# Graph layer on one core: another order of the same ScalarE and VectorE work in the edge stage

## The chip, the cores and the metric

The kernel runs on one core of one Trainium2 chip. The metric is the device time of one execution in microseconds (us); the kernel before was run three times. The engines of the core are called PE (TensorE; PEld is its weight load), ACT (ScalarE), DVE (VectorE), POOL (GpSimd) and SP (SyncE). Each has one queue and takes its instructions in order; between engines, order is made by semaphores alone.

## The reference

One step of a gated graph layer over N = 50000 nodes with D = 256 features and E = 25000 edges. `iw` and `ow` are the two edge weights; the column mean and variance are taken over all nodes.

```python
h0 = maximum(layernorm(x, axis=-1), 0)                    # per row
h  = (h0 - mean(h0, 0)) * rsqrt(var(h0, 0) + eps) * gamma + beta
feat_in, feat_out = h @ W_in + b_in, h @ W_out + b_out
a_in  = segment_sum(feat_in[src]  * iw[:, None], dst, N)
a_out = segment_sum(feat_out[dst] * ow[:, None], src, N)
xi = concatenate((a_in, a_out), 1) @ W_x2i + b_x2i        # -> i_i, i_n
hh = h @ W_h2h                                            # -> h_i, h_n
gate, new = sigmoid(i_i + h_i), tanh(i_n + h_n)
out = x + new + gate * (h - new)
```

The kernel multiplies W_in with the upper half of W_x2i, and W_out with the lower half, once (M, 256 x 512 each). An edge then adds a weighted row of h0, times M, to a row of the pre-gate table of its target node.

## The kernel before

The program has three stages. The first reads x in groups of 512 rows, finds row and column statistics, and clears the pre-gate table in HBM. The third reads x and the pre-gate table, adds the node's own product and makes the output. The change lies in the second, the edge stage, and both other stages are left as they are.

The edge stage takes the edges in 196 tiles of 128. Each tile has two directions, IN and OUT. `over_tiles` (L287) writes the first eight and the last eight tiles out one by one and runs a loop of four tiles a turn between them; four iterations ahead of tile 0 (`AHEAD`, L280) fill the pipeline with what is there. Each engine has a function `tile(t, turn, b)` that writes out, by hand, the order of its work for iteration t; its steps belong to tiles from t - 1 to t + 7. Buffers are kept for four tiles (`SLOTS`). `before(engine, sem, step, lag)` (L47) waits until the use of a buffer `lag` steps ago is over.

A tile goes this way through the engines (the iteration in which a step is done stands in brackets, for tile T).

- POOL gathers the 128 source rows of x for each direction into `xg` by an indirect DMA (L444; iteration T - 7) and adds the 128 finished rows to the pre-gate table by another, with addition in the DMA (L458; iteration T). Its program is written out tile by tile: scatter IN, gather IN, scatter OUT, gather OUT. A scatter waits for the row numbers (`rows_u_ready`), for the rows (`pre_in_saved` or `pre_out_saved`), and until the scatter of the same direction one tile before has landed. A gather waits for the relu of four tiles before (`g_ready`).
- DVE finds the row statistics of what was gathered: `spread_of` (L800, e_stats) and `variance` (L806, e_mv) [T - 4]. ACT takes the root, `deviation` (L576, e_std) [T - 4]. DVE makes scale and offset from it, `e_factor` (L814, e_r) and `e_offset` (L818, e_b) [T - 3]. ACT applies them with `relu` (L580, g), one instruction a direction [T - 3].
- DVE compares node numbers in `merges` (L822) [T - 3]: which edges of the tile share a target. The result `merge` carries the edge weights; `carry` and `cross` say which rows go on to the next tile or from IN to OUT; the row numbers are finished in `name_dummies`, `move_rows` (L855) and `name_rows` (L861, rows_u) [T].
- PE multiplies g with merge (`merge_rows`, `sum_weights`) [T - 2], which gives the transposed, merged rows in PSUM. ACT rounds them to a high part (`split_g`, L593, gT_hi) and DVE makes the low part (`split_g`, L779, gT_lo) [T - 2]. The sums of the weights go the same way (`split_s`: L588 on ACT, s_hi; L793 on DVE, s4) [T - 2].
- PE multiplies the rows with M in three products of high and low parts (`project`, L1042) [T]. It first adds the rows that the OUT half of the tile before hands on (`add_carry`, L1057; needs `out_lo` of T - 1), and to the OUT half what the IN half hands on (`add_cross`, L1065; needs `in_lo` of T). For this, each result is rounded by ACT (`split_in` in_hi L559, `split_out` out_hi L569), its low part made by DVE (in_lo L785, out_lo L790), and the whole saved by ACT (`save_in` L564, `save_out` L574) for the scatter.

So each iteration holds two round trips PE, ACT, DVE, PE: one over in_hi and in_lo, one over out_hi and out_lo. PE's order in iteration t is: `project` IN, `merge_rows` IN and `sum_weights` of t + 2, `add_carry`, `project` OUT, `merge_rows` OUT of t + 2, `add_cross`, `spread_indices` of t + 4.

Ahead of the tiles, ACT saves three constants (`save_constants`) and DVE corrects them (`constant`, L772), right behind its first prologue iteration:

```python
            tile(-AHEAD, -1, 0)
            link(constant(IN))
            link(constant(OUT))
            constant(2).then_inc(spare_used, 1)
```

The step from statistics to offset has one wait in each of its functions:

```python
            def e_factor(t, b):
                dve.wait_ge(estd_ready, t + 1)
...
            def e_offset(t, b):
                dve.wait_ge(erstd_ready, t + 1)
```

Of the kernel before, what the change touches and what calls it, by code (L numbers as in the profile page):

```python
# [31 lines left out]
ACT = mybir.ActivationFunctionType  # L32
# [3 lines left out]
SLOTS = 4  # L36
GATE_SETS = 3
IN, OUT = 0, 1


def value(engine, n):


    return n if isinstance(n, int) else engine.to_reg(n)


def before(engine, sem, step, lag, per=1):  # L47


    if not (isinstance(step, int) and step < lag):  # L50
        engine.wait_ge(sem, (step - lag + 1) * per)


def build(nc, x, src, dst, w_in_edge, w_out_edge, gamma, beta, W_in, b_in, W_out, b_out, W_x2i, b_x2i, W_h2h, out):
# [39 lines left out]
    with ctx:  # L94
        def sb(name, shape, dt=F32):
            return ctx.enter_context(nc.sbuf_tensor(name, shape, dt))
# [57 lines left out]
        g = sb("g", [P, SLOTS, 2, D])  # L154
# [3 lines left out]
        e_r = sb("e_r", [P, SLOTS, 2])  # L158
        e_b = sb("e_b", [P, SLOTS, 2])
# [29 lines left out]
        xg = [[pres_flat[:, GATHERED + (d * SLOTS + b) * D:GATHERED + (d * SLOTS + b + 1) * D] for b in range(SLOTS)] for d in range(2)]  # L189
# [24 lines left out]
        def sems(names):  # L214
            return [sem(name) for name in names.split()]
# [20 lines left out]
        estats_ready, evar_ready, estd_ready, erstd_ready, eln_ready, g_ready = sems(  # L236
            "estats_ready evar_ready estd_ready erstd_ready eln_ready g_ready")
        merge_ready, dups_ready, kept_ready, rows_f_ready, cross_ready, carry_ready, to_dummy_ready, moved_ready, rows_u_ready = sems(
            "merge_ready dups_ready kept_ready rows_f_ready cross_ready carry_ready to_dummy_ready moved_ready rows_u_ready")
        gT_ready, gT_hi_ready, gT_lo_ready = sems("gT_ready gT_hi_ready gT_lo_ready")  # L240
# [56 lines left out]
        def is_tile(t):  # L297
            return not isinstance(t, int) or 0 <= t < TILES
# [206 lines left out]
        def _(act):  # L505
# [50 lines left out]
            def split_in(t, b):  # L556
                act.wait_ge(pre_in_ready, t + 1)
                before(act, pre_out_ready, t, 2)
                nc.scalar.copy(in_hi[:, b % 2, :], pre_ps[IN][b % 2][:, :]).then_inc(in_hi_ready, 1)  # L559

            def save_in(t, b):
                act.wait_ge(in_lo_ready, t + 1)
                before(act, scattered[IN], t, SLOTS, 16)
                nc.scalar.copy(pre_new[IN][b][:, :], pre_ps[IN][b % 2][:, :]).then_inc(pre_in_saved, 1)  # L564

            def split_out(t, b):
                act.wait_ge(pre_out_ready, t + 1)
                before(act, pre_in_ready, t + 1, 2)
                nc.scalar.copy(out_hi[:, b % 2, :], pre_ps[OUT][b % 2][:, :]).then_inc(out_hi_ready, 1)  # L569

            def save_out(t, b):
                act.wait_ge(out_lo_ready, t + 1)
                before(act, scattered[OUT], t, SLOTS, 16)
                nc.scalar.copy(pre_new[OUT][b][:, :], pre_ps[OUT][b % 2][:, :]).then_inc(pre_out_saved, 1)  # L574

            def deviation(t, b):  # L576
                act.wait_ge(evar_ready, t + 1)
                nc.scalar.activation(e_std[:, b, :], e_mv[:, b, :, 1], ACT.Sqrt, bias=eps_col[:]).then_inc(estd_ready, 1)

            def relu(t, b):  # L580
                act.wait_ge(eln_ready, t + 1)
                before(act, gT_ready, t, SLOTS)
                for d in range(2):
                    ins = nc.scalar.activation(g[:, b, d, :], xg[d][b], ACT.Relu,  # L584
                                               bias=e_b[:, b, d:d + 1], scale=e_r[:, b, d:d + 1])
                ins.then_inc(g_ready, 1)

            def split_s(t, b):  # L588
                act.wait_ge(s_ready, t + 1)
                before(act, s4_ready, t, 2)  # L590
                nc.scalar.copy(s_hi[:, b % 2], s_ps).then_inc(s_hi_ready, 1)  # L591

            def split_g(t, b):  # L593
                act.wait_ge(gT_ready, t + 1)
                before(act, pre_out_ready, t, SLOTS)
                nc.scalar.copy(gT_hi[:, b], gT_ps[b % 2]).then_inc(gT_hi_ready, 1)  # L596

            def tile(t, turn, b):
                if is_tile(t - 1):
                    save_out(t - 1, (b - 1) % SLOTS)  # L600
                if is_tile(t + 3):
                    relu(t + 3, (b + 3) % SLOTS)
                if is_tile(t + 2):
                    split_s(t + 2, (b + 2) % SLOTS)
                if is_tile(t):
                    split_in(t, b)
                    save_in(t, b)
                if is_tile(t + 4):
                    deviation(t + 4, b)
                if is_tile(t + 2):  # L610
                    split_g(t + 2, (b + 2) % SLOTS)
                if is_tile(t):
                    split_out(t, b)
# [36 lines left out]
        def _(dve):  # L650
# [92 lines left out]
            def stage(t, b):  # L743
                v.tensor_copy(cols[:, b, :], edge_cols[:, bass.ds(t, 1), :].rearrange("p a k -> p (a k)")).then_inc(cols_ready, 1)
            stage(0, 0)

            for c in range(KC):
                ins = v.bn_aggr(bn_mv[:, c, :], col_stats[:, c].rearrange("p g s -> p (g s)"))
# [7 lines left out]
            for c in range(KC):  # L756
# [3 lines left out]
                ins = v.tensor_scalar(rep[:, 1, c, :], ones[:], bn_C[:, c:c + 1], None, ALU.mult)  # L760
# [27 lines left out]
            def split_out(t, b):  # L788
                dve.wait_ge(out_hi_ready, t + 1)
                v.tensor_tensor(out_lo[:, b % 2, :], pre_ps[OUT][b % 2][:, :], out_hi[:, b % 2, :].bitcast(F32),  # L790
                                ALU.subtract).then_inc(out_lo_ready, 1)

            def split_s(t, b):  # L793

                dve.wait_ge(s_hi_ready, t + 1)
                before(dve, pre_out_ready, t, SLOTS)
                v.scalar_tensor_tensor(s4[0:4, b].rearrange("p d r -> p (d r)"), s_hi[:, b % 2].bitcast(F32), row_masks[0:4, 1:2],
                                       s_ps, ALU.mult, ALU.add).then_inc(s4_ready, 1)
# [7 lines left out]
            def variance(t, b):  # L806
                done = value(dve, t + 1)
                dve.wait_ge(pool_const, 1)
                dve.wait_ge(estats_ready, done)
                for d in range(2):  # L810
                    ins = v.bn_aggr(e_mv[:, b, d, :], e_stats[:, b, d, :])  # L811
                ins.then_inc(evar_ready, 1)

            def e_factor(t, b):  # L814
                dve.wait_ge(estd_ready, t + 1)
                v.reciprocal(e_r[:, b, :], e_std[:, b, :]).then_inc(erstd_ready, 1)

            def e_offset(t, b):  # L818
                dve.wait_ge(erstd_ready, t + 1)
                v.scalar_tensor_tensor(e_b[:, b, :], e_mv[:, b, :, 0], -1.0, e_r[:, b, :], ALU.mult, ALU.mult).then_inc(eln_ready, 1)  # L820
# [34 lines left out]
            def move_rows(t, b):  # L855
                dve.wait_ge(to_dummy_ready, t + 1)
                dve.wait_ge(cross_ready, t + 1)
                dve.wait_ge(carry_ready, min(t + 1, TILES - 1) if isinstance(t, int) else t + 1)
                v.scalar_tensor_tensor(moved[:, b, :], taken[:, b, :], 0.0, to_dummy[:, b, :], ALU.is_gt, ALU.mult).then_inc(moved_ready, 1)  # L859

            def name_rows(t, b):  # L861
                for d in range(2):
                    before(dve, scattered[d], t, SLOTS, 16)
                dve.wait_ge(moved_ready, t + 1)
                v.tensor_tensor(rows_u[:, b, :], moved[:, b, :], rows_f[:, b, :], ALU.add).then_inc(rows_u_ready, 1)

            def tile(t, turn, b):
                if is_tile(t + 3):
                    e_factor(t + 3, (b + 3) % SLOTS)
                if is_tile(t - 1):  # L870
                    split_out(t - 1, (b - 1) % SLOTS)
                if is_tile(t + 3):
                    e_offset(t + 3, (b + 3) % SLOTS)
                    merges(t + 3, (b + 3) % SLOTS)
                if is_tile(t + 5):
                    stage(t + 5, (b + 5) % SLOTS)
                if is_tile(t):
                    name_dummies(t, b)
                    split_in(t, b)
                    move_rows(t, b)  # L880
                if is_tile(t + 2):
                    split_s(t + 2, (b + 2) % SLOTS)
                if is_tile(t + 4):
                    spread_of(t + 4, turn + 1, b)
                if is_tile(t):
                    name_rows(t, b)
                if is_tile(t + 4):
                    variance(t + 4, b)
                if is_tile(t + 2):
                    split_g(t + 2, (b + 2) % SLOTS)  # L890
            tile(-AHEAD, -1, 0)
# [254 lines left out]
```

## Time and profile before

| | us |
|---|---|
| median of 3 runs | 2520.37 (2517.18 to 2520.85) |
| profiled execution | 2520.93 |
| its span | 2519.2 |
| PE, PEld busy | 2202.0, 1675.7 |
| DVE busy | 2131.4 |
| ACT busy | 1548.2 |
| POOL busy | 1804.4 |

The page of the profile gives busy time by engine, the span in 40 slices, DMA queues, the chain of work that ended last, and the costliest groups of instructions. The slices show three stretches: up to some 415 us (DMA near full), the edge stage from about 462 to 1775 us (DVE at 8 tenths, POOL at 7, PE at 9 in each slice), and the third stage (DVE and POOL at 9). In a timeline a bracket behind a row says how long the engine had stood idle before it and what ended that; a row without bracket followed its predecessor closely, or overlapped it. Starts of short DVE instructions are closer together than they are long, since they overlap. "issue" stands where the profile shows nothing that was waited for.

### The profile page before, as it was taken

To read this page: it belongs to the slowest core of one execution; us is meant where nothing else is said; L and a number is where in the kernel's file an instruction comes from. 1 tells how busy PE (TensorE), PEld (TensorE's weight loads), DVE (VectorE), ACT (ScalarE), POOL (GpSimd) and SP (SyncE) were. 2 spreads that over 40 slices of the span, in tenths; PEclk is the share of its full clock that TensorE was granted. 3 is DMA by queue.
4 is the path that set the end of the run, shared out by engine and by line. 5 is a ranking of instruction groups with operands and counts; after the bars stand their busy time and mean duration, and the time that the engine had idled before them with its cause. 6 is when DMAs were issued, how large, how long until landed. Compare 5 with 4: busy or idle time off the path is not lost.

```text
span 2519.2 us, 43529 instructions
## 1 busy us (share of the span) xinstructions
PE 2202.0 (87%) x10237; PEld 1675.7 (67%) x10237; DVE 2131.4 (85%) x7509; ACT 1548.2 (61%) x3058; POOL 1804.4 (72%) x1496
## 2 busy tenths in 40 slices
PE   3555555899999999999999999999999999999998
PEld 1444343666766676667667666767788888878886
DVE  3888887888888888888888888887799999999998
ACT  1666654566666666666666666666666666666665
POOL 3111111677777777777777777776899999999999
PEclk9555555999999999999999999999999999999999
DMA  8999994577777777777777777777778787787776
GB/s 333 397 397 400 397 399 183 121 116 117 116 119 116 118 118 115 117 118 117 117 116 117 118 116 118 118 115 104 222 280 286 274 284 278 277 285 273 282 282 222
DMA packets 147618, 516.21 MB, mean 205 GB/s; under 512 B 20844, under 2 KB 21624, under 8 KB 122616
## 3 DMA queue, kind: packets, MB, share of 16 engines
q0 software_dynamic: 90336, 259.32, 49.1%
q1 hardware_dynamic: 57240, 256.43, 28.5%
q8 instruction: 14, 0.23, 0.0%
q14 instruction: 28, 0.23, 0.0%
HBM read 258.68 MB, written 256.98 MB: 205 GB/s over the span
## 4 chain that ended last, share of the span: by engine, by line
DVE 25%; issue 21%; ACT 21%; POOL 20%; DMA 9%; PE 2%; DVEq 1%; ACTq 1%; SPq 1%; POOLq 0%
POOL hs L476 9%; POOL hs L481 9%; ACT g L584 8%; DMA xs<-in_x 8%; DVE e_stats L803 6%; DVE out_lo L790 4%; ACT gT_hi L596 4%; DVE gT_lo L781 4%; ACT in_hi L559 4%; DVE ln_stats L722 2%; DVE e_mv L811 2%; ACT hs L512 2%; ACT s_hi L591 2%; POOL g L487 2%; DVE moved L859 1%
## 5 line engine op out<-in xcount | busy, mean ns | idle before, releaser
L458 POOL DMA_INDIRECT pre_gates<-pres,rows_u x392 | 620.1, 1582 | 210.8 <-issue 139.3
L444 POOL DMA_INDIRECT pres<-in_x,gather_cols x392 | 385.4, 983 | 168.3 <-issue 62.7
L512 ACT ACTIVATE hs<-xs,ln_b,ln_r 128x256 f32<-128x256 f32 (+1 forms) x782 | 416.1, 592 | 69.3 <-DMA xs<-in_x 69.1
L991 PE MATMUL psum<-ident,hs 128*128 128x128 f32 (+1 forms) x782 | 191.3, 426 | 186.1 <-ACT hs L512 185.9
L1023 PE MATMUL psum<-M_hi,gT_hi 128*128 128x512 f32 x784 | 326.3, 416 | 0.0
L1023 PE MATMUL psum<-Wh_hi,gT_hi 128*128 128x512 f32 (+1 forms) x782 | 310.9, 398 | 0.0
L1025 PE MATMUL psum<-M_hi,gT_lo 128*128 128x512 f32 x784 | 310.7, 396 | 0.0
L1024 PE MATMUL psum<-Wh_lo,gT_hi 128*128 128x512 f32 (+1 forms) x782 | 309.0, 395 | 0.0
L1024 PE MATMUL psum<-M_lo,gT_hi 128*128 128x512 f32 x784 | 308.8, 394 | 0.0
L1025 PE MATMUL psum<-Wh_hi,gT_lo 128*128 128x512 f32 (+1 forms) x782 | 307.7, 393 | 0.0
L991 PEld LDWEIGHTS psum<-ident,hs 128*128 128x128 f32 (+1 forms) x782 | 153.1, 223 | 224.7 <-issue 157.9
L434 POOL DMA_DIRECT2D pre_gates<-pres x94 | 50.0, 532 | 323.6 <-DMA pre_gates<-pres 323.6
L781 DVE TENSOR_TENSOR gT_lo<-psum,gT_hi 128x512 fp32r<-128x512 f32 x196 | 135.5, 691 | 163.7 <-ACT gT_hi L596 163.7
L1034 PEld LDWEIGHTS psum<-merge,g 128*128 128x128 f32 x1568 | 236.7, 191 | 37.4 <-issue 1.3
L476 POOL TENSOR_TENSOR hs<-hs,A_rows 128x512 f32<-128x512 f32 x196 | 254.0, 1296 | 3.8 <-PE psum L1104 3.8
L481 POOL TENSOR_TENSOR hs<-hs,C_rows 128x512 f32<-128x512 f32 x196 | 253.3, 1292 | 0.3
L487 POOL TENSOR_TENSOR g<-hs,xs 128x512 f32<-128x512 f32 x196 | 252.2, 1287 | 1.1 <-DVE hs L933 1.1
L912 DVE TENSOR_TENSOR psum<-psum,pres 128x1024 f32<-128x1024 f32 x196 | 239.7, 1223 | 9.5 <-DMA pres<-pre_gates 8.5
L1034 PE MATMUL psum<-merge,g 128*128 128x128 f32 x1568 | 239.7, 275 | 0.0
L574 ACT COPY pres<-psum 128x512 f32<-128x512 f32 x196 | 115.0, 587 | 185.5 <-DVE out_lo L790 181.5
L584 ACT ACTIVATE g<-pres,e_b,e_r 128x256 f32<-128x256 f32 x392 | 214.3, 596 | 2.9 <-DVE e_b L820 2.9
L564 ACT COPY pres<-psum 128x512 f32<-128x512 f32 x196 | 115.0, 587 | 162.2 <-DVE in_lo L785 148.2
(148 smaller groups left out, 5376.5 us busy)
## 6 DMA issues: line engine op xcount, KB each, us to landing
pre_gates<-pres POOLq DMA_DIRECT2D x98, 1024.0 KB, 7.7
xs<-in_x SPq DMA_DIRECT2D x194, 512.0 KB, 5.0
pres<-pre_gates SPq DMA_DIRECT2D x97, 1024.0 KB, 6.9
out<-g SPq DMA_DIRECT2D x97, 512.0 KB, 4.8
pres<-in_x,gather_cols POOLq DMA_INDIRECT x392, 3.6
pre_gates<-pres,rows_u POOLq DMA_INDIRECT x392, 4.8
Wx<-in_L_gnn_W_x2i POOLq DMA_DIRECT2D x2, 512.0 KB, 8.5
xs<-in_x SPq DMA_DIRECT2D x2, 336.0 KB, 4.3
```

What stands on the lines that cost most here:

```text
L444: nc.gpsimd.indirect_dma_start(out=xg[d][t % SLOTS], out_offset=None, in_=x, in_offset=bass.IndirectOffsetOnAxis(ap=gather_cols[:, t, d:d ...
L458: nc.gpsimd.indirect_dma_start(out=pre, out_offset=bass.IndirectOffsetOnAxis(ap=rows_u[:, t % SLOTS, d:d + 1], axis=0), in_=pre_new[d][t % ...
L476: nc.gpsimd.tensor_tensor(h, h, A_rows[0:p.parts, 0:p.rows, :], ALU.mult).then_inc(bn_scaled, 1)
L481: nc.gpsimd.tensor_tensor(h, h, C_rows[0:p.parts, 0:p.rows, :], ALU.add).then_inc(bn_h_ready, 1)
L487: nc.gpsimd.tensor_tensor(results[p.slot % 2][0:p.parts, p.j0:p.j1, :], hs[0:p.parts, p.slot, p.j0:p.j1, :], xs[0:p.parts, p.slot, p.j0:p. ...
L512: ins = nc.scalar.activation(hs[0:n_p, b, j, :], xs[0:n_p, b, j, :], ACT.Relu, bias=ln_b[0:n_p, bass.ds(group, 1), j], scale=ln_r[0:n_p, b ...
L584: ins = nc.scalar.activation(g[:, b, d, :], xg[d][b], ACT.Relu, bias=e_b[:, b, d:d + 1], scale=e_r[:, b, d:d + 1])
L991: ins = transpose(hT_ps1[b][c][:, j * n_p:(j + 1) * n_p], hs[0:n_p, b, j, c * P:(c + 1) * P], ident[0:n_p, 0:n_p])
L1023: mm(to, left_hi, right_hi, start=first, stop=False)
L1024: mm(to, left_hi, right_lo, start=False, stop=False)
L1025: return mm(to, left_lo, right_hi, start=False, stop=last)
L1034: ins = mm(gT_ps[b % 2][:, d, c, :], g[:, b, d, c * P:(c + 1) * P], merge[:, b, d, :], start=True, stop=True)
```

## The change

The same instructions are issued, in another order, on ACT and DVE. On ACT, `relu` is given a direction, and its IN half goes to the head of the iteration, ahead of `save_out`; the OUT half stays where it was. On DVE, `e_factor` and `e_offset` of a tile are done one iteration sooner, for tile t + 4, directly behind `variance`; they stood around `split_out`. `split_s` goes from behind `move_rows` to ahead of `name_dummies` and `split_in`; `move_rows` goes behind `spread_of`; and `name_rows`, which stood ahead of `variance`, now stands between `e_factor` and `e_offset`. PE, POOL and SP keep their programs.

```diff
--- before.py
+++ after.py
@@ -577,13 +577,13 @@
                 act.wait_ge(evar_ready, t + 1)
                 nc.scalar.activation(e_std[:, b, :], e_mv[:, b, :, 1], ACT.Sqrt, bias=eps_col[:]).then_inc(estd_ready, 1)
 
-            def relu(t, b):
-                act.wait_ge(eln_ready, t + 1)
-                before(act, gT_ready, t, SLOTS)
-                for d in range(2):
-                    ins = nc.scalar.activation(g[:, b, d, :], xg[d][b], ACT.Relu,
-                                               bias=e_b[:, b, d:d + 1], scale=e_r[:, b, d:d + 1])
-                ins.then_inc(g_ready, 1)
+            def relu(t, b, d):
+                if d == IN:
+                    act.wait_ge(eln_ready, t + 1)
+                    before(act, gT_ready, t, SLOTS)
+                ins = nc.scalar.activation(g[:, b, d, :], xg[d][b], ACT.Relu, bias=e_b[:, b, d:d + 1], scale=e_r[:, b, d:d + 1])
+                if d == OUT:
+                    ins.then_inc(g_ready, 1)
 
             def split_s(t, b):
                 act.wait_ge(s_ready, t + 1)
@@ -596,10 +596,12 @@
                 nc.scalar.copy(gT_hi[:, b], gT_ps[b % 2]).then_inc(gT_hi_ready, 1)
 
             def tile(t, turn, b):
+                if is_tile(t + 3):
+                    relu(t + 3, (b + 3) % SLOTS, IN)
                 if is_tile(t - 1):
                     save_out(t - 1, (b - 1) % SLOTS)
                 if is_tile(t + 3):
-                    relu(t + 3, (b + 3) % SLOTS)
+                    relu(t + 3, (b + 3) % SLOTS, OUT)
                 if is_tile(t + 2):
                     split_s(t + 2, (b + 2) % SLOTS)
                 if is_tile(t):
@@ -865,27 +867,28 @@
                 v.tensor_tensor(rows_u[:, b, :], moved[:, b, :], rows_f[:, b, :], ALU.add).then_inc(rows_u_ready, 1)
 
             def tile(t, turn, b):
-                if is_tile(t + 3):
-                    e_factor(t + 3, (b + 3) % SLOTS)
                 if is_tile(t - 1):
                     split_out(t - 1, (b - 1) % SLOTS)
                 if is_tile(t + 3):
-                    e_offset(t + 3, (b + 3) % SLOTS)
                     merges(t + 3, (b + 3) % SLOTS)
                 if is_tile(t + 5):
                     stage(t + 5, (b + 5) % SLOTS)
+                if is_tile(t + 2):
+                    split_s(t + 2, (b + 2) % SLOTS)
                 if is_tile(t):
                     name_dummies(t, b)
                     split_in(t, b)
-                    move_rows(t, b)
-                if is_tile(t + 2):
-                    split_s(t + 2, (b + 2) % SLOTS)
                 if is_tile(t + 4):
                     spread_of(t + 4, turn + 1, b)
                 if is_tile(t):
+                    move_rows(t, b)
+                if is_tile(t + 4):
+                    variance(t + 4, b)
+                    e_factor(t + 4, b)
+                if is_tile(t):
                     name_rows(t, b)
                 if is_tile(t + 4):
-                    variance(t + 4, b)
+                    e_offset(t + 4, b)
                 if is_tile(t + 2):
                     split_g(t + 2, (b + 2) % SLOTS)
             tile(-AHEAD, -1, 0)
```

## Rows read from the trace of the kernel before

**Rows 1.** Windows: from:to us, length, busy PE PEld DVE ACT POOL, clock, DMA.
```profile
600.00:1700.00 1100.00, 1044.54 (x4910) 767.71 (x4909) 917.13 (x4419) 677.69 (x1473) 839.40 (x655) 1.00 0.74 117
1760.00:1780.00 20.00, 16.56 (x62) 12.02 (x62) 5.15 (x14) 10.05 (x19) 14.00 (x11) 0.83 0.70 93
```

**Rows 2.** Waits, 600 to 1700 us: who for whom, us in total, times, longest.
```profile
DVE gT_lo L781 <- ACT gT_hi L596: 136.2, 163, 0.8
```

**Rows 3.** Timeline of DVE, one tile: start, us, line, operation, idle before.
```profile
1006.97 0.25 DVE L811 BATCH_NORM_AGGREGATE e_mv<-e_stats 128x2 f32<-128x6 f32 x2
...
1008.05 0.69 DVE L781 TENSOR_TENSOR gT_lo<-psum,gT_hi 128x512 fp32r<-128x512 f32 x1 [0.83 <-ACT gT_hi L596]
1008.66 0.15 DVE L816 RECIPROCAL e_r<-e_std 128x2 f32<-128x2 f32 x1
1008.73 0.67 DVE L790 TENSOR_TENSOR out_lo<-psum,out_hi 128x512 fp32r<-128x512 f32 x1
1009.32 0.15 DVE L820 SCALAR_TENSOR_TENSOR e_b<-e_mv,e_r 128x2 f32<-128x2 f32 x1
1009.38 0.15 DVE L827 TENSOR_TENSOR shift<-dummy_rows,cols 128x2 f32<-128x2 f32 x1
...
1011.39 0.15 DVE L853 TENSOR_TENSOR to_dummy<-dummy_rows,rows_f 128x2 f32<-128x2 f32 x1
1011.76 0.69 DVE L785 TENSOR_TENSOR in_lo<-psum,in_hi 128x512 fp32r<-128x512 f32 x1 [0.22 <-ACT in_hi L559]
...
1013.49 0.13 DVE L865 TENSOR_TENSOR rows_u<-moved,rows_f 128x2 uint32<-128x2 f32 x1
1013.67 0.25 DVE L811 BATCH_NORM_AGGREGATE e_mv<-e_stats 128x2 f32<-128x6 f32 x2
```

**Rows 4.** Timeline of ACT, the same tile.
```profile
1007.91 0.59 ACT L569 CAST out_hi<-psum 128x512 fp32r<-128x512 f32 x1
1009.43 0.59 ACT L574 COPY pres<-psum 128x512 f32<-128x512 f32 x1 [0.93 <-DVE out_lo L790]
1009.91 1.09 ACT L584 ACTIVATE g<-pres,e_b,e_r 128x256 f32<-128x256 f32 x2
...
1011.16 0.57 ACT L559 CAST in_hi<-psum 128x512 fp32r<-128x512 f32 x1
```

**Rows 5.** Timeline of PE, the same tile.
```profile
1009.54 0.47 PE L1062 MATMUL psum<-out_hi,carry 128*128 128x512 f32 x1 [0.17 <-DVE out_lo L790]
...
1012.51 0.50 PE L1069 MATMUL psum<-in_hi,cross 128*128 128x512 f32 x1 [0.19 <-DVE in_lo L785]
```

**Rows 6.** Timeline of POOL, rows of the whole edge stage.
```profile
476.62 1.58 POOL L458 DMA_INDIRECT pre_gates<-pres,rows_u  x1 [0.30 <-issue]
...
489.33 1.58 POOL L458 DMA_INDIRECT pre_gates<-pres,rows_u  x1 [0.31 <-issue]
...
577.72 1.59 POOL L458 DMA_INDIRECT pre_gates<-pres,rows_u  x1 [0.99 <-issue]
...
1717.76 1.58 POOL L458 DMA_INDIRECT pre_gates<-pres,rows_u  x1 [1.51 <-issue]
...
1733.66 1.58 POOL L458 DMA_INDIRECT pre_gates<-pres,rows_u  x1 [0.30 <-DVE rows_u L865]
...
1765.02 1.55 POOL L458 DMA_INDIRECT pre_gates<-pres,rows_u  x1 [1.72 <-DMA pre_gates<-pres,rows_u]
...
1770.64 1.55 POOL L458 DMA_INDIRECT pre_gates<-pres,rows_u  x1 [1.79 <-DMA pre_gates<-pres,rows_u]
```

**Rows 7.** Timeline of DVE, the prologue.
```profile
442.64 0.47 DVE L775 TENSOR_SCALAR xs<-const,row_masks 4x512 f32<-4x512 f32 x1 [1.41 <-ACT const L545]
...
443.82 0.17 DVE L816 RECIPROCAL e_r<-e_std 128x2 f32<-128x2 f32 x1
444.02 0.16 DVE L820 SCALAR_TENSOR_TENSOR e_b<-e_mv,e_r 128x2 f32<-128x2 f32 x1
```

**Rows 8.** Timeline of ACT, the prologue.
```profile
443.50 0.29 ACT L578 ACTIVATE e_std<-e_mv,eps_col 128x2 f32<-128x2 f32 x1
```

## The prediction

> **What bounds the kernel now.** I read the stages first, by busy time. From 600 to 1700 us the edge stage is uniform: PE issues 4910 matmuls in 1100 us, 30 to a tile, so one tile takes 6.72 us; the clock is full, yet PE, DVE and POOL are busy for 0.95, 0.83 and 0.76 of it [rows 1]. No engine is full, so a loop of waits sets the pace. The waits name it: DVE stands 0.83 us before gT_lo, for ACT's gT_hi, 163 times, that is in every tile [rows 2]. The rows of one tile show the loop. On DVE, e_mv starts at 1006.97 and takes 0.25; then nothing until gT_lo at 1008.05 (ACT makes e_std, 0.03 after e_mv ends, and gT_hi meanwhile); then e_r, out_lo, e_b, shift; from shift at 1009.38 to to_dummy at 1011.39 DVE never rests; 0.22 of rest before in_lo, which waits for ACT's in_hi; the next e_mv starts at 1013.67, 6.70 later [rows 3]. On ACT, out_hi ends at 1008.50, ACT rests 0.93 until out_lo exists, saves out, runs both relus and s_hi, and starts in_hi only at 1011.16 [rows 4]. PE rests only 0.17 and 0.19 us per tile, before the first product with out_lo and the first with in_lo [rows 5], so it needs at most 6.70 - 0.36 = 6.34 us per tile (an upper bound: its late weight loads are in it). POOL issues two scatters and two gathers per tile. When it has a backlog it takes 12.71 us for the two tiles from 476.62 to 489.33, 6.355 per tile, with 0.30 before each issue [rows 6]; that is a floor under any gain.
>
> **The change part by part.** No instruction is added or removed; every queue is in order, so only places count.
>
> ACT: relu of the IN half moves ahead of save_out. Its scale and offset now come a tile earlier, so it needs nothing late and fits the 0.93 of rest: each relu takes half of 1.09 [rows 4]. in_hi moves up by about 0.55, from 1011.16 to some 1010.6. If that cover failed, the relu would delay save_out by at most 0.55, and nothing on the loop reads that.
>
> DVE, the loop. (a) e_factor and e_offset go from around out_lo to behind variance, into the 0.83 us rest. e_std is ready 0.33 after e_mv ends (0.03, and 0.29 for the same operation in the prologue [rows 8]); e_r then, e_b 0.20 later (444.02 against 443.82 in the prologue, where e_b waits for e_r alone [rows 7]), done 0.33 + 0.20 + 0.16 = 0.69 after e_mv, before 0.83. Out of the loop go the steps gT_lo to out_lo less gT_lo's own (1008.66 to 1008.73: 0.07) and e_b to shift (0.06) [rows 3]. (b) name_rows goes into the same rest: a slot of 0.07, taken like e_r's. rows_u is later by about 0.9 within the tile. (c) s_hi's correction goes ahead of in_lo and move_rows behind e_stats: their slots stay in the loop. But in_lo now starts about 0.39 later in DVE's row, while in_hi is 0.55 earlier, so the rest before in_lo goes: 1011.39 to 1011.76 less a slot of 0.07 is 0.30. New loop: 6.70 - 0.30 - 0.07 - 0.06 - 0.07 = 6.20 us per tile. What waits behind the new e_r wait: rows_u and through it POOL's scatter, e_b, gT_lo. gT_lo waits longer anyway.
>
> PE: its at most 6.34 lies near 6.20; without the late weight loads it is less. It would not be the first to bind, because POOL is: 6.355 and, in 11 tiles, 17 apart, a longer stand. The first shows 0.99 instead of 0.30, the last 1.51, where 0.30 to 0.66 is usual [rows 6]: 0.69 to 1.21 extra, and I take 1.0. Mean 6.355 + 1.0 / 17 = 6.41 us per tile. So half of the loop's 0.50 is taken back by POOL.
>
> **The sum.** Gathers end with tile 188. From the IN scatter of tile 2 (476.62) to that of tile 189 (1733.66) is 1257.0 us for 187 tiles. New: 187 x 6.355 + 11 x 1.0 = 1199.4, a gain of 57.6. Tail: the last six tiles take 1733.66 to 1770.64, 37.0 us; the last of them is 5.62, where one scatter waits for the one before to land [rows 6]. With a backlog all six go so: 33.7, a gain of 3.3 (bounds 0 and 3.3). Prologue, a loss: DVE's e_r of tile 0 now stands ahead of the three constants and waits for ACT's e_std at 443.50 [rows 8]. Before, the constants were done by then. One takes 442.64 to about 443.82, 1.18 us [rows 7]; three are 3.5, all of it ahead of the first merges. rows_u of tile 0 is 0.9 later, and three shorter tiles give back about 0.6: 3.8 us (bounds 0, if other work hides it, and 7, if PE starts later on a low clock). Net 57.6 + 3.3 - 3.8 = 57.1. The profiled execution is 2520.93 us (span 2519.2, 1.7 around it), 0.56 above the median of the three runs: 2520.9 - 57.1 = 2463.8, say 2464 us.
>
> **A rule weighed.** The issues of POOL are no faster and hardly slower beside a busy DVE: a scatter takes 1.58 us in the stage, where DVE is busy 0.83, and 1.55 in the tail [rows 6], where DVE is busy for 5.15 of 20 us [rows 1]. That is 0.03 an issue. The Trainium skill (SBUF — State Buffer, "Who interferes with whom") says that GpSimd and VectorE share a port pair as an exclusive lock, so that a VectorE operation in a two-port mode keeps GpSimd from writing descriptors; a DVE packed more densely would then slow POOL. By the rows, four issues at 0.03 times the rise in density (6.72 / 6.41) are under 0.01 us per tile, 1 us in all.
>
> **The rivals.**
> (A) Forecast: the loop falls to 6.20 and POOL's issue pace of 6.41 binds. 2464 us, itself 2456 to 2474. Chance 0.60.
> (B) The loop shrinks, but stops above POOL's pace, by a wait I priced too low: s_hi too late for its earlier place, e_b running past 0.83, or PE's 6.34 with its stands shifted elsewhere. Each 0.1 us above 6.41 costs 187 x 0.1 = 18.7 us. At 6.55: 2464 + 26 = 2490. For it: PE's bound is close. Against it: gT_lo has 0.14 in hand. Chance 0.22.
> (C) No change, since the loop that I drew is not the one that turns: for instance POOL's backlog makes gathers late, and DVE's e_stats waits for them instead. Gathers run seven tiles ahead, which speaks against it. 2520. Chance 0.06.
> (D) Slower: POOL's issues lengthen beside the denser DVE. Place: every scatter and gather, 4 x 187 = 748 issues, now on the path. Price: 7.5 us for each 0.01 us of an issue. It decides from (6.72 - 6.41) / 4 = 0.08 an issue; by one small DVE operation of 0.15 (the length of to_dummy [rows 3]) in every second issue, 0.075 on average, it is even, and in every issue it is 2464 + 112 = 2576. Against it: the 0.03 above, and that POOL held 6.355 in the stage itself. The Trainium skill's rule above (SBUF — State Buffer) would have it so. Chance 0.08.
> (E) POOL goes faster than 6.355, and the loop's 6.20 shows: 187 x 0.52 = 97 us, less the prologue, about 2427. No row has POOL so fast. Chance 0.04.
>
> **How the numbers follow.** Within 0.2% (5 us) counts as no change, about what a measurement of this kernel can tell from none. Faster: A, B and E, 0.86; same: C, 0.06; slower: D, 0.08. The range that holds 8 in 10 takes A with its bounds (no long stands and no prologue loss on one side, 7 us of prologue and no gain in the tail on the other) and most of B: 2454 to 2492 us.
>
> **What would show it.** Right, if the profile after shows POOL's issues 0.30 apart through nearly all of the stage, a period near 6.41, DVE's rest before gT_lo shrunk to about 0.1 to 0.2 with e_r, rows_u and e_b in it, and later in the stage DVE or ACT standing for POOL (e_stats for a gather), with the first scatter 3 to 4 us later than now. Wrong, if POOL still rests between issues while the period is above 6.45 (B: read what DVE stands for), if POOL's scatter issues take over 1.65 us (D), or if the period is 6.7 (C).

## The result and the profile after

The changed kernel takes 2451.13 us (median of 4 runs, 2449.12 to 2458.42), the kernel before beside it 2520.61 (4 runs, 2517.18 to 2528.21). The ratio is 0.9733, 95% interval 0.9712 to 0.9755: faster, by 67 us of the 2520. The forecast was 2464, 57 us; the time measured lies 3 us below the low end of its range. Taken again beside the last experiments, the changed kernel took 2459.1 us (kernel before: 2523.9), inside the range; the ratio, 0.9748 [0.973, 0.9766], is a gain of 64 us. So the 3 us lie within what the two measurements differ by, while a gain above 57 shows in both. The profiled execution of the changed kernel is 2449.6 us, its span 2448.0.

Lines of the changed kernel are up to 3 higher than before (ACT's by none, DVE's by 2, PE's by 3). First the busy time of 600 to 1700 us, in the order of columns of [rows 1]:

```profile
600.00:1700.00 1100.00, 1087.14 (x5178) 810.96 (x5177) 990.39 (x4593) 718.42 (x1551) 878.01 (x683) 1.00 0.79 123
```

DVE's share rose from 0.83 to 0.90, POOL's from 0.76 to 0.80. The waits of the same stretch (who for whom, us in total, times, longest):

```profile
ACT pres L564 <- DVE in_lo L787: 221.3, 170, 1.4
POOL pre_gates L458 <- issue: 103.1, 333, 0.7
...
DVE e_r L818 <- ACT e_std L578: 61.3, 169, 0.4
...
DVE e_stats L805 <- DMA pres<-in_x,gather_cols: 9.0, 32, 1.2
```

The wait of gT_lo for gT_hi [rows 2] is gone. DVE now stands before e_r in every tile, where its list of a tile reaches ACT's e_std, and before e_stats for a gather in 32 of 172 tiles, 9.0 us in all by this view. The row of POOL's scatters names no data that they wait for: 333 stands of 0.31 us on average, two to a tile, which is the usual 0.30 between two issues. One tile on DVE (start, duration, line, operation, idle before), to be held against [rows 3]:

```profile
1006.47 0.68 DVE L792 TENSOR_TENSOR out_lo<-psum,out_hi 128x512 fp32r<-128x512 f32 x1
1007.07 0.15 DVE L829 TENSOR_TENSOR shift<-dummy_rows,cols 128x2 f32<-128x2 f32 x1
...
1009.53 0.14 DVE L855 TENSOR_TENSOR to_dummy<-dummy_rows,rows_f 128x2 f32<-128x2 f32 x1
1009.60 0.67 DVE L787 TENSOR_TENSOR in_lo<-psum,in_hi 128x512 fp32r<-128x512 f32 x1
...
1011.03 0.25 DVE L813 BATCH_NORM_AGGREGATE e_mv<-e_stats 128x2 f32<-128x6 f32 x2
1011.64 0.17 DVE L818 RECIPROCAL e_r<-e_std 128x2 f32<-128x2 f32 x1 [0.36 <-ACT e_std L578]
1011.86 0.16 DVE L867 TENSOR_TENSOR rows_u<-moved,rows_f 128x2 uint32<-128x2 f32 x1
1011.93 0.15 DVE L822 SCALAR_TENSOR_TENSOR e_b<-e_mv,e_r 128x2 f32<-128x2 f32 x1
1012.12 0.69 DVE L783 TENSOR_TENSOR gT_lo<-psum,gT_hi 128x512 fp32r<-128x512 f32 x1
1012.73 0.68 DVE L792 TENSOR_TENSOR out_lo<-psum,out_hi 128x512 fp32r<-128x512 f32 x1
```

The rest before in_lo is gone, and e_r, rows_u and e_b fill the stretch from e_mv to gT_lo, where DVE stands 0.36 and no longer 0.83. POOL through the stage, for [rows 6]:

```profile
460.09 1.65 POOL L458 DMA_INDIRECT pre_gates<-pres,rows_u  x1 [7.11 <-DVE rows_u L867]
...
473.45 1.58 POOL L458 DMA_INDIRECT pre_gates<-pres,rows_u  x1 [0.30 <-issue]
...
664.00 1.58 POOL L458 DMA_INDIRECT pre_gates<-pres,rows_u  x1 [0.30 <-issue]
...
673.73 1.58 POOL L458 DMA_INDIRECT pre_gates<-pres,rows_u  x1 [0.51 <-issue]
...
998.30 1.58 POOL L458 DMA_INDIRECT pre_gates<-pres,rows_u  x1 [0.69 <-issue]
...
1001.48 1.58 POOL L458 DMA_INDIRECT pre_gates<-pres,rows_u  x1 [0.30 <-issue]
...
1663.00 1.58 POOL L458 DMA_INDIRECT pre_gates<-pres,rows_u  x1 [0.30 <-issue]
...
1696.69 1.55 POOL L458 DMA_INDIRECT pre_gates<-pres,rows_u  x1 [1.04 <-DMA pre_gates<-pres,rows_u]
```

From the IN scatter of tile 2 (473.45) to that of tile 189 (1663.00) it is 1189.55 us, 6.361 a tile, where it was 1257.0. Of the eleven long stands seven can still be told from the usual 0.30, at the same tiles, before the OUT scatter (673.73 is tile 33, 998.30 tile 84). They are 0.39 to 0.71 long (0.51 and 0.69 in these two), where they were 1.5 to 1.6 before; the other four cannot be told apart from it. That POOL is what the stage waits for is seen in how far its scatters lie behind their input, the row names of the same tile on DVE. In the kernel before, tile 32:

```profile
677.28 0.13 DVE L865 TENSOR_TENSOR rows_u<-moved,rows_f 128x2 uint32<-128x2 f32 x1
677.78 1.58 POOL L458 DMA_INDIRECT pre_gates<-pres,rows_u  x1 [0.30 <-DVE rows_u L865]
```

In the changed kernel, tiles 32 and 85 (their scatters stand in the fence above):

```profile
658.98 0.16 DVE L867 TENSOR_TENSOR rows_u<-moved,rows_f 128x2 uint32<-128x2 f32 x1
...
992.37 0.16 DVE L867 TENSOR_TENSOR rows_u<-moved,rows_f 128x2 uint32<-128x2 f32 x1
```

rows_u of tile 32 ends at 659.14 and its scatter starts at 664.00, 4.9 us later; of tile 85 at 992.53 and 1001.48, 9.0 us later. Before, that distance was 0.37 (tile 32, 677.41 to 677.78). From about tile 55 on it stays at 8.2 to 9.0 us: DVE is then held back by POOL, through the gathers (experiment 1 shows the place).

### The profile page after: what moved, and what is told of

Its sections match the earlier page's. It is cut to its first block, busy times and chain, and to the rows that moved or that the text cites. A ratio compares the mean times of both kernels' runs of the same rounds, so it can differ in the third digit from the quotient of the medians.

```text
span 2448.0 us, 43529 instructions
## 1 busy us (share of the span) xinstructions
PE 2183.4 (89%) x10237; PEld 1676.0 (68%) x10237; DVE 2167.8 (89%) x7509; ACT 1551.6 (63%) x3058; POOL 1804.4 (74%) x1496
## 4 chain that ended last, share of the span: by engine, by line
DMA 36%; POOL 30%; issue 14%; DVE 13%; ACT 4%; PE 2%; SPq 1%; POOLq 0%; DVEq 0%; ACTq 0%
DMA pre_gates<-pres,rows_u 27%; POOL hs L481 10%; POOL hs L476 10%; DMA xs<-in_x 8%; POOL pres L444 6%; POOL pre_gates L458 2%; ACT hs L512 2%; DVE ln_stats L724 2%; POOL g L487 2%; DVE e_stats L805 1%; DVE out_lo L792 1%; DVE in_lo L787 1%; DVE junk L831 1%; ACT gT_hi L596 1%; DVE gT_lo L783 1%
## 5 line engine op out<-in xcount | busy, mean ns | idle before, releaser
L458 POOL DMA_INDIRECT pre_gates<-pres,rows_u x392 | 620.4, 1583 | 141.1 <-issue 115.9
L564 ACT COPY pres<-psum 128x512 f32<-128x512 f32 x196 | 115.0, 586 | 256.0 <-DVE in_lo L787 252.0
L476 POOL TENSOR_TENSOR hs<-hs,A_rows 128x512 f32<-128x512 f32 x196 | 266.5, 1360 | 6.4 <-PE psum L1107 6.4
L481 POOL TENSOR_TENSOR hs<-hs,C_rows 128x512 f32<-128x512 f32 x196 | 265.8, 1356 | 0.3
L487 POOL TENSOR_TENSOR g<-hs,xs 128x512 f32<-128x512 f32 x196 | 264.7, 1351 | 0.8 <-DVE hs L936 0.8
L584 ACT ACTIVATE g<-pres,e_b,e_r 128x256 f32<-128x256 f32 x392 | 237.0, 606 | 0.9 <-DVE e_b L822 0.9
L630 ACT CAST gT_hi<-psum 128x512 fp32r<-128x512 f32 x196 | 114.7, 585 | 154.5 <-PE psum L1107 153.1
L635 ACT ACTIVATE psum<-psum 128x1024 f32<-128x1024 f32 x196 | 196.6, 1003 | 20.7 <-DVE psum L915 18.9
```

What stands on the lines that cost most here:

```text
L458: nc.gpsimd.indirect_dma_start(out=pre, out_offset=bass.IndirectOffsetOnAxis(ap=rows_u[:, t % SLOTS, d:d + 1], axis=0), in_=pre_new[d][t % ...
L476: nc.gpsimd.tensor_tensor(h, h, A_rows[0:p.parts, 0:p.rows, :], ALU.mult).then_inc(bn_scaled, 1)
L481: nc.gpsimd.tensor_tensor(h, h, C_rows[0:p.parts, 0:p.rows, :], ALU.add).then_inc(bn_h_ready, 1)
L487: nc.gpsimd.tensor_tensor(results[p.slot % 2][0:p.parts, p.j0:p.j1, :], hs[0:p.parts, p.slot, p.j0:p.j1, :], xs[0:p.parts, p.slot, p.j0:p. ...
```

## The experiments

Times are medians with their range; "2 to 189" is the time from the IN scatter of tile 2 to that of tile 189 in the profiled execution (187 tiles), worked out from POOL's rows as above; "first" is the first scatter's distance from the start of bn_mv, DVE's last long operation of stage 1. Rows of waits in this section are of the stretch from 600 to 1600 us.

| kernel | time, us | ratio [95%] | first | 2 to 189 | a tile |
|---|---|---|---|---|---|
| before | 2520.6 | 1 | 41.55 | 1257.04 | 6.722 |
| changed | 2451.1 (2449.1–2458.4, 4) | 0.9733 [0.9712, 0.9755] | 45.33 | 1189.55 | 6.361 |
| changed, again | 2459.1 (2455.6–2461.0, 4) | 0.9748 [0.973, 0.9766] | 45.90 | 1191.83 | 6.373 |
| changed, no OUT gather | 2423.2 (1) | | 46.57 | 1159.05 | 6.198 |
| before, no OUT gather | 2517.9 (1) | | 43.24 | 1256.81 | 6.721 |
| VectorE's order alone | 2452.5 (2445.3–2453.6, 4) | 0.9718 [0.9695, 0.974] | 46.20 | 1189.68 | 6.362 |
| ScalarE's order alone | 2528.8 (2524.9–2529.5, 7) | 1.003 [1.0019, 1.0042] | 43.32 | 1266.68 | 6.774 |
| split_s alone | 2461.8 (2459.1–2465.6, 4) | 0.9769 [0.9751, 0.9788] | 41.82 | 1200.23 | 6.418 |
| offsets alone | 2508.3 (2504.4–2511.5, 4) | 0.995 [0.993, 0.9969] | 47.50 | 1246.51 | 6.666 |
| changed, constants first | 2452.0 (2447.1–2453.3, 5) | 0.9719 [0.9702, 0.9736] | 43.21 | 1190.10 | 6.364 |
| before + 4 memsets a tile | 2518.2 (1) | | 41.55 | 1257.08 | 6.722 |
| changed + 12 memsets a tile | 2550.3 (2544.6–2558.7, 4) | 1.0117 [1.0088, 1.0147] | 45.74 | 1283.90 | 6.866 |
| before + 12 memsets a tile | 2547.7 (2538.6–2549.2, 4) | 1.0101 [1.0084, 1.0118] | 42.72 | 1283.91 | 6.866 |

They ran in four groups, each beside the kernel before, and each ratio is taken within its group: the result (kernel before 2520.6 us), experiments 1 to 3 and 7 (2522.5), 4 to 6 and 8 (2520.1), and 9 to 11 (2523.9).

**1. POOL given less work.** The changed kernel without the OUT gather; statistics and relu of the OUT half read the IN rows, so the output is another. POOL's list of a tile loses one issue.

```diff
-                    if t + GATHERS_AHEAD < TILES:
+                    if t + GATHERS_AHEAD < TILES and d == IN:
                         gather(t + GATHERS_AHEAD, d)
-                dve.wait_ge(gathered[b], turn * 32 + 32)
+                dve.wait_ge(gathered[b], turn * 16 + 16)
```

> The changed kernel without the OUT gather (the OUT rows are taken from the IN gather, so the result is another; ACT, DVE and PE do the same work). Theory 'POOL's issues set the pace': with two scatters and one gather a tile POOL needs 2 x 1.88 + 1.28 = 5.04 us, no longer the longest, and the loop over DVE and ACT shows: 6.20 to 6.25 us a tile instead of 6.355, 20 to 29 us less than the changed kernel, about 2421 to 2430 us; POOL then rests over 1 us a tile. Rival 'the loop of waits came to rest at 6.35 by itself, and POOL only shares its pace': still 6.35 a tile, 2445 to 2455 us.

```profile
600.00:1600.00 1000.00, 1000.00 (x4838) 754.14 (x4836) 924.48 (x4349) 673.17 (x1451) 669.14 (x484) 1.00 0.75 106
```

```profile
POOL pre_gates L458 <- DVE rows_u L866: 234.0, 162, 1.6
DVE e_r L817 <- ACT e_std L577: 58.3, 161, 0.4
```

With POOL's list shortened, the window (busy times as in the first fence) has 4838 matmuls in 1000 us, 30 to a tile: 6.20 us a tile, the loop that the prediction had worked out from VectorE's rows. POOL's scatters wait for rows_u again, in every tile. So in the changed kernel 6.36 is POOL's and 6.20 the loop's. PE's rows fill all of this window, but nobody waits for PE in it: the second row is all that VectorE stands for, and ScalarE waits only for VectorE and for scatters to land. e_std itself starts when VectorE's e_mv ends, so 6.20 is VectorE's own list with the turn over e_std. In the changed kernel VectorE's step from in_lo to e_stats, which needs the gather, takes 0.74 us on average and here 0.60 (both 950 to 1690 us); every other step of its list differs by no more than about 0.01. That is where POOL's late gathers hold VectorE.

**2. The same cut in the kernel before.** Same edit, on the old order.

> The kernel before, likewise without the OUT gather (the result is another). Theory: before the change POOL was not on the path, so its lighter load changes nothing: 6.70 to 6.72 us a tile, 2515 to 2523 us. Rival 'POOL's long stands, 17 tiles apart, held the tiles up before the change too': the stands no longer reach anybody, 11 x 0.7 to 1.2 us less, 2507 to 2513 us.

```profile
600.00:1600.00 1000.00, 949.57 (x4464) 698.26 (x4462) 857.75 (x4016) 616.62 (x1340) 617.56 (x447) 1.00 0.69 98
```

4464 matmuls, 6.72 a tile, as with the gather. POOL was not on the path before.

**3. VectorE's order alone.** The changed kernel with ScalarE's old order:

```diff
-                    relu(t + 3, (b + 3) % SLOTS, IN)
                     save_out(t - 1, (b - 1) % SLOTS)
-                    relu(t + 3, (b + 3) % SLOTS, OUT)
+                    relu(t + 3, (b + 3) % SLOTS)
```

> DVE's new order with ACT's old one (both relus behind save_out). Theory: in_hi then starts 2.43 us after out_lo does, as in the kernel before, and in_lo could start at 3.03; DVE gets to in_lo 0.59 + 2.01 + 0.39 + 0.07 = 3.06 after out_lo's start, so no wait comes back, the loop stays near 6.20, POOL's 6.355 binds, and the time is that of the changed kernel within 5 us (2445 to 2456). Rival 'ACT's move brings in_hi forward and is what the gain hangs on': in_lo waits 0.3 to 0.5 us a tile again, 6.5 to 6.7, 2480 to 2515 us.

```profile
476.72 1.58 POOL L458 DMA_INDIRECT pre_gates<-pres,rows_u  x1 [0.30 <-issue]
...
1666.40 1.58 POOL L458 DMA_INDIRECT pre_gates<-pres,rows_u  x1 [0.30 <-issue]
```

1189.68 us from tile 2 to tile 189, against 1189.55: the whole gain without ScalarE's half.

**4. ScalarE's order alone.** The kernel before, and in ScalarE's tile:

```diff
+                    relu(t + 3, (b + 3) % SLOTS, IN)
                     save_out(t - 1, (b - 1) % SLOTS)
-                    relu(t + 3, (b + 3) % SLOTS)
+                    relu(t + 3, (b + 3) % SLOTS, OUT)
```

> The kernel before, with ScalarE's new order alone (the first relu ahead of save_out, the second behind it); VectorE's order is the old one. Theory (VectorE's own list of a tile sets 6.70 us, and only VectorE's order shortens it): in_hi comes at about the same moment as before, because out_lo, which save_out waits for, stands where it stood; VectorE still rests 0.22 to 0.30 us before in_lo; period 6.65 to 6.75, time 2515 to 2525. Rival (ScalarE's new order is a part of the gain, because an earlier relu lets it reach in_hi earlier): period falls by up to 0.3, time down to 2465.

```profile
1003.14 0.67 DVE L792 TENSOR_TENSOR out_lo<-psum,out_hi 128x512 fp32r<-128x512 f32 x1
...
1006.25 0.69 DVE L787 TENSOR_TENSOR in_lo<-psum,in_hi 128x512 fp32r<-128x512 f32 x1 [0.27 <-ACT in_hi L559]
...
1009.92 0.67 DVE L792 TENSOR_TENSOR out_lo<-psum,out_hi 128x512 fp32r<-128x512 f32 x1
```

```profile
ACT g L584 <- DVE e_b L822: 146.8, 147, 1.0
```

Slower, by 0.3%, a little past the range expected. From out_lo to in_lo it takes 3.11 us here and took 3.03 [rows 3] (1008.73 to 1011.76): in the old VectorE order e_b comes behind out_lo, the first relu waits for it (the last row, in every tile), and what stands behind that relu on ScalarE, in_hi among it, comes a little later. So the half of the change that touches ScalarE gains nothing, and by itself costs 0.05 us a tile: over all tiles of 600 to 1600 us the step from out_lo to in_lo is 3.11 on average and was 3.06, and the step from in_lo to the next out_lo is unchanged.

**5. split_s alone.** The kernel before, with one move:

```diff
+                if is_tile(t + 2):
+                    split_s(t + 2, (b + 2) % SLOTS)
                 if is_tile(t):
                     name_dummies(t, b)
                     split_in(t, b)
                     move_rows(t, b)
-                if is_tile(t + 2):
-                    split_s(t + 2, (b + 2) % SLOTS)
```

> The kernel before, with one edit: split_s of tile t+2 ahead of split_in of tile t, so that VectorE's 2 us of shift lie between in_hi's start and in_lo. Theory: the rest before in_lo (0.30 of a period with its following wait, term one of the sum) goes, the three others stay: VectorE's loop 6.40, which is 0.045 above POOL's issue pace of 6.355, so VectorE still sets the period: 187 x 0.30 = 56 us, time about 2464 (2457 to 2475). The four terms are not additive then: this one alone nearly reaches POOL's floor. Rival (the rest comes back in another place of the list, as a wait for save_in or for PE): period over 6.6, time over 2500.

```profile
DVE gT_lo L781 <- ACT gT_hi L596: 130.5, 156, 0.8
```

```profile
475.75 1.58 POOL L458 DMA_INDIRECT pre_gates<-pres,rows_u  x1 [0.30 <-issue]
...
1005.40 1.58 POOL L458 DMA_INDIRECT pre_gates<-pres,rows_u  x1 [1.17 <-issue]
...
1675.98 1.58 POOL L458 DMA_INDIRECT pre_gates<-pres,rows_u  x1 [0.30 <-issue]
```

As expected: 58 us below the kernel before beside it. One move of a short instruction is nearly the whole change: it leaves the half of the loop in which VectorE is the path (in_lo to out_lo) for the half in which VectorE rested for ScalarE (out_lo to in_lo). On average the first half fell from 3.67 to 3.27 us, and the second rose from 3.06 to 3.15. The wait of gT_lo is still there; only the rest before in_lo has gone. POOL's stand of tile 84 (1005.40) is 1.17 here, 0.87 over 0.30. VectorE still sets the pace: averaged by their place between two long stands, its tiles take 6.41 to 6.47 us everywhere, while POOL goes at about 6.355 behind each stand until it has caught up, before the next.

**6. The offsets and the row names alone.** In the kernel before, e_factor and e_offset leave their places around split_out, and

```diff
+                    variance(t + 4, b)
+                    e_factor(t + 4, b)
                     name_rows(t, b)
-                    variance(t + 4, b)
+                    e_offset(t + 4, b)
```

> The kernel before, with the other half of VectorE's edits alone: e_factor, e_offset (of tile t+4, right behind its variance) and name_rows moved; split_s and ScalarE's order as before. Theory (three short rests of 0.06 to 0.07 each go, and the one before in_lo stays): VectorE's loop 6.70 - 0.20 = 6.50, 187 x 0.20 = 37 us, less 3.8 of the prologue: time about 2487 (2478 to 2500). Rival (an instruction moved earlier just lengthens the rest before in_lo, because in_hi is what the loop waits for): period 6.65 to 6.75, time 2518 to 2526.

```profile
DVE e_r L816 <- ACT e_std L578: 54.4, 150, 0.4
DVE in_lo L785 <- ACT in_hi L559: 45.7, 150, 0.3
```

A miss: 12 us, not 33. The expectation took the loop to be VectorE's list with its rests. It runs through ScalarE: out_lo, save_out, relus, s_hi, in_hi, in_lo. In that half only e_b was taken out of VectorE's list, which just lengthens the rest: in_lo waits 0.3 us for in_hi in each of 150 tiles. What counts is the other half, from in_lo to out_lo, where VectorE itself is the path; it lost 0.056 (6.722 to 6.666), about the slot of one short instruction. The terms do not add up one by one: alone the two parts give 0.30 (experiment 5) and 0.06 a tile, together, with POOL out of the way, 0.52 (6.722 to 6.198, experiment 1; the missing gather by itself gives nothing, experiment 2). That the small ones pay only once the rest before in_lo is gone fits this.

**7. Constants ahead of the first scale.** The changed kernel, with e_factor and e_offset of tile 0 behind the three constants:

```diff
             constant(2).then_inc(spare_used, 1)
+            e_factor(0, 0)
+            e_offset(0, 0)
```

> The changed kernel with the three constants ahead of e_r and e_b of tile 0 on DVE, as they stood before the change. Theory: the prologue's 3.8 us come back: the first scatter starts 41.5 us after bn_mv instead of 45.3, and since POOL is bound from there on, all of it reaches the end: 3 to 4 us under the changed kernel, about 2446 to 2448 us. Rival 'the prologue's loss is caught up later': no difference, under 1 us.

```profile
418.35 2.80 DVE L750 BATCH_NORM_AGGREGATE bn_mv<-col_stats 128x2 f32<-128x588 f32 x1
```

```profile
458.51 0.47 DVE L799 SCALAR_TENSOR_TENSOR s<-s_hi,row_masks,psum 4x256 fp32r<-4x256 f32 x1 [0.97 <-ACT s_hi L591]
...
461.56 1.65 POOL L458 DMA_INDIRECT pre_gates<-pres,rows_u  x1 [8.21 <-DVE rows_u L867]
```

The first scatter comes 43.21 us after bn_mv (418.35 to 461.56), 2.1 earlier than in the changed kernel. The sign is the one expected, half the size: VectorE, earlier now, stands 0.97 us for ScalarE's s_hi at the new place of split_s in tile 0 (458.51), which the expectation had not counted. In the time nothing is to be told apart (2452.0 against 2451.1 and 2459.1), where 2446 to 2448 was expected.

**8. Four memsets of 128x1 a tile on POOL, in the kernel before.**

```diff
             for t in range(TILES):
+                for k in range(4):
+                    nc.gpsimd.memset(pool_junk[:, 4 * t + k:4 * t + k + 1], 0.0)
                 for d in range(2):
```

> The kernel before, with four memsets of 128x1 added to POOL ahead of each tile's two scatters (they write a tile of their own). Two questions. First, POOL's slack: four such memsets in a row start 0.03 us apart and last 0.10 at the program's start, so POOL gets 0.2 to 0.5 us more a tile, 6.55 to 6.85; VectorE's 6.70 should hide the most of it: period 6.70 to 6.85. Second, what spaces the long stands of POOL, which come every 17 tiles in the kernel before: if it is the count of instructions in POOL's straight program (4 DMAs and 8 waits a tile, 12; with 4 memsets 16), they come about 12.75 tiles apart; if it is the count of DMAs, still 17 tiles; if it is time, 114 us, also some 17 tiles.

```profile
685.84 1.57 POOL L459 DMA_INDIRECT pre_gates<-pres,rows_u  x1 [1.47 <-issue]
...
800.16 1.57 POOL L459 DMA_INDIRECT pre_gates<-pres,rows_u  x1 [1.46 <-issue]
```

POOL's extra hides (2518.2 us, 6.722 a tile). The long stands are at tiles 33 and 50, 17 apart as before, though a tile now has a third more instructions: they do not go by the count of POOL's instructions.

**9, 10, 11. Twelve memsets a tile, in both kernels, and the changed kernel again.** The loop of experiment 8 with another count:

```diff
+                for k in range(12):
+                    nc.gpsimd.memset(pool_junk[:, 12 * t + k:12 * t + k + 1], 0.0)
```

> The changed kernel with twelve memsets of 128x1 on POOL ahead of each tile's two scatters. Four of them took 0.20 us and lengthened POOL's issues by 0.06 a tile (six gaps of 0.30, then 0.16); eight more at 0.03 each make 0.30 a tile in all. Theory (POOL's issues set the period after the change): 6.355 + 0.30 = 6.65, 187 x 0.30 = 56 us slower than the changed kernel, about 2507 (2495 to 2520). Rival (VectorE's and TensorE's loop sets it, and POOL's waits only show it): POOL's extra hides, time 2450 to 2460. The stands, which cost 1.2 us in all where POOL was late all the time: still every 17 tiles, and small (0.4 to 0.7 in place of 0.30), since POOL is later still.

> The kernel before with the same twelve memsets a tile: POOL's list becomes 6.65 a tile, still under VectorE's 6.70. Theory: no difference, 2515 to 2527; the same 0.30 us of POOL work that costs the changed kernel 56 us costs nothing here. Rival (POOL's work is on the path of the kernel before too): 2575. The stands: with POOL's slack down to 0.05 a tile, 0.85 us every 17 tiles may just not fit any more, which would bring up to 10 us.

> The changed kernel once more, as the neighbour of the two runs with memsets: 2449 to 2458, and the edge stage 1239 to 1241 us from its first scatter to its last; stands every 17 tiles of 0.4 to 0.7 us in place of 0.30. If the stands were full here (1.2 over 0.30), the first profile of the changed kernel was a lucky one and the edge stage would be 8 us longer.

POOL in the changed kernel with twelve, and what VectorE waits for in it:

```profile
474.88 0.98 POOL L445 DMA_INDIRECT pres<-in_x,gather_cols  x1 [0.30 <-issue]
...
475.85 0.44 POOL L469 MEMSET pool_junk<- 128x1 bf16 x12
...
476.68 1.58 POOL L459 DMA_INDIRECT pre_gates<-pres,rows_u  x1 [0.39 <-issue]
...
1760.58 1.58 POOL L459 DMA_INDIRECT pre_gates<-pres,rows_u  x1 [0.39 <-issue]
```

```profile
DVE e_stats L808 <- DMA pres<-in_x,gather_cols: 79.6, 145, 1.2
```

POOL in the kernel before with twelve, and in the changed kernel again:

```profile
468.48 1.58 POOL L459 DMA_INDIRECT pre_gates<-pres,rows_u  x1 [0.39 <-issue]
...
1752.39 1.58 POOL L459 DMA_INDIRECT pre_gates<-pres,rows_u  x1 [0.39 <-issue]
```

```profile
479.42 1.58 POOL L458 DMA_INDIRECT pre_gates<-pres,rows_u  x1 [0.30 <-issue]
...
1671.25 1.58 POOL L458 DMA_INDIRECT pre_gates<-pres,rows_u  x1 [0.31 <-issue]
```

The dose was larger than expected: twelve memsets take 0.44, and 0.39 of idle time follows where 0.30 stood alone, so POOL's list grows by 0.51 a tile (6.866 less 6.355) and not by 0.30. Both times therefore lie outside what was expected (2495 to 2520 and 2515 to 2527). With the measured dose the theory's sum holds: 187 x 0.51 = 95 us above 2451 to 2459 is 2546 to 2554, measured 2550. The rival, that POOL's extra hides in the changed kernel, is out; VectorE's e_stats stands for a gather in 145 tiles, that is in each. At 6.87 POOL's list is longer than the old loop's 6.70 too, so the expectation of no difference for the kernel before fell with the dose; it is 24 us slower. Both orders then take the same time to 0.01 us (1283.90 and 1283.91): once POOL's list is the longest, VectorE's order is worth nothing. The changed kernel taken again came out 1 us above the 2449 to 2458 expected, with stands of 0.44 to 0.66, as expected.

## Why the prediction was right in its direction and short by ten

The mechanism held: VectorE's loop fell to 6.20 (experiment 1), POOL's issue pace bound instead (1, 2 and 9 to 11), and the gain is what lies between 6.72 and POOL's pace. By the prediction's own terms:

- **187 tiles at 6.355 plus eleven stands of 1.0: a gain of 57.6 forecast, 67.5 measured** (1257.04 less 1189.55). This is the step that failed, and in one factor. 187 x 6.355 is 1188.4, so the eleven stands cost 1.2 us together, 0.1 each, not 11. In the other kernels with VectorE's new order they cost 1.3, 1.7 and 3.4 (experiments 3, 7 and the repetition). Their length was read off a kernel in which a scatter starts 0.37 us behind its row names; in the changed one it starts 2.8 us (tile 17) to 9.0 us behind them, and there the same stand shows nothing to 0.4 over the usual 0.30. Where scatters follow within 0.7 to 1.8 us, it keeps 0.87 (experiment 5); so 1.0 was also a little high for the full length. The 9.9 us of this term are what the forecast lacks: 57.1 + 9.9 = 67.0, and the ratio gives 67.3.
- **The tail, a gain of 3.3:** 1663.00 to 1696.69 is 33.7, as forecast.
- **The prologue, a loss of 3.8:** the first scatter comes 45.33 us after bn_mv (414.76 to 460.09), before 41.55 (420.79 to 462.34), 3.78 later. Six kernels with the old place of tile 0's e_r had 41.55 to 43.32, six with the new one 45.33 to 47.50 (experiment 6 the longest): 3.8 between the means. Experiment 7 took back only 2.1 to 2.7 of it: with the constants out of the way, the stand of 0.97 for s_hi comes to light, which the rows of the changed kernel do not have.
- **The split of VectorE's 0.50.** The sum was right (6.198 in experiment 1). The 0.30 of in_lo's rest is real by itself (experiment 5: 6.418); of the 0.20 of the three slots only 0.056 is (experiment 6). ScalarE's earlier relu, on which the prediction leaned for in_hi, was not needed (3) and does harm by itself (4).
- **Rivals.** B did not happen: no rest stayed above POOL's pace. C's time did not come either; but the wait that C named, e_stats for late gathers, is the one by which POOL holds VectorE in the changed kernel, from about tile 55 on. D: a scatter takes 1583 ns on average and 1582 before, a gather 983 both times, with VectorE's share up by 0.07. The Trainium skill's lock between GpSimd and VectorE (SBUF — State Buffer, "Who interferes with whom") thus costs these issues nothing that the rows of this case show. E: no POOL issue came closer than 0.30 to the one before.
- **The range.** Its low end was drawn at 2454, though its own bounds, without stands (11) and without prologue loss (3.8), reach to 2464 - 14.8 = 2449. Had it stood there, it would have held the 2451.

The span of the profiled execution fell by 71.2, more than the terms: 67.5 + 3.3 - 3.8 make 67.0, and 0.2 come from the first two tiles and the last scatter. The other 4 lie outside the edge stage: stage 1, which the change does not touch, ended 6.0 us earlier (bn_mv at 414.76 and 420.79), the stretch behind the last scatter is 2.1 longer. That is no effect of the change: bn_mv started at 415.1 in experiment 2, which has the old order, and at 420.2 in the changed kernel run again.

## What to carry to other kernels

In a loop of waits through two engines, move an engine's instructions out of the stretch in which it is the path and into the one in which it rests for the other: one such move (split_s) gave 58 us, the others by themselves 12. What the loop loses beyond the next engine's list of issues is not paid out, so work out that list first; a few tiny instructions added to it show whether it binds. A stand measured where an engine waits for its data need not cost the same where the engine is late with ready data: put both, the full length and nothing, into the range.

## What was not expected of the hardware

POOL's long stands come every 17 tiles, at tiles 33, 50, 67 and so on, in the kernel before and in the changed one, 114.3 us apart in the one (688.87 to 803.18) and 108.1 on average in the other (673.73 to 998.30 is three times that); and four more instructions a tile leave them there (experiment 8). So neither time nor the number of instructions spaces them; the number of indirect DMAs, 68 in 17 tiles, fits, and so would any count by tile. The Trainium skill (DMA: Bandwidth & Descriptors, "SWDGE vs HWDGE vs iDMA") says that GpSimd appends the descriptors of each of its DMAs to rings; a stand by count of DMAs would agree with some periodic step there, but no run here shows one. With twelve memsets a tile no stand is visible from tile 25 to tile 187 in either kernel, and with three DMAs a tile none shows in experiment 1, neither every 68 DMAs nor every 17 tiles, though before the gathers and the OUT scatters POOL's idle time is the bare 0.30 there. So no count alone accounts for them. What they are, and why they shrink when POOL is late with ready inputs, stays open: only the sizes were measured.

Twelve memsets of 128x1 in a row cost POOL 0.51 us a tile, not the 0.30 extrapolated from four: the idle time behind them was 0.39 after twelve and 0.16 after four.
